# Decoder layer on 8 cores: rotary halves turned by transfers for six projection jobs, their sine products on GpSimd, and other idle matmuls in the prologue

**Profile.** The page is one execution under the profiler, slowest core; times in us unless marked ns, Lnnn a source line. Parts: engine busy times, 40 slices in busy tenths (PEclk is TensorE's granted clock), DMA queues, the critical chain, the costliest instruction groups (busy, mean ns, idle before and its releaser), DMA issues. The chain is left out here.

```text
span 209.5 us, 3514 instructions; the slowest of 8 cores (205.9 to 209.5 us)
## 1 busy us (share of the span) xinstructions
PE 193.5 (92%) x1293; PEld 125.7 (60%) x1293; DVE 149.6 (71%) x272; ACT 118.0 (56%) x208; POOL 103.1 (49%) x86
## 2 busy tenths in 40 slices
PE   7599989999999999999999999997899899987994
PEld 7467768745544546536464455575886444466993
DVE  3369946686989989979979978477967886026324
ACT  2258796897989676696466564441315376850020
POOL 7233566659476785774957654908030970001000
PEclk9958995999999999999999999999999999999999
DMA  5983265525404350510699900000000000000000
GB/s 93 249 222 73 57 150 116 136 61 120 21 0 105 75 125 6 119 31 7 147 239 305 325 38 0 0 3 0 0 3 0 3 0 0 3 0 3 0 2 13
DMA packets 8189, 14.94 MB, mean 71 GB/s; under 512 B 1931, under 2 KB 3083, under 8 KB 8012
## 3 DMA queue, kind: packets, MB, share of 16 engines
q1 hardware_dynamic: 8172, 14.72, 29.3%
HBM read 8.36 MB, written 0.07 MB: 40 GB/s over the span
## 5 line engine op out<-in xcount | busy, mean ns | idle before, releaser
L1185 ACT ACTIVATE probs<-bank 128x512 f32<-128x512 f32 x64 | 38.1, 599 | 21.8 <-PE bank L547 20.9
L906 DVE TENSOR_REDUCE mneg<-bank 128x1 fp32r<-128x512 f32 x64 | 42.2, 673 | 10.9 <-PE bank L518 10.7
L1300 POOL TENSOR_TENSOR psums<-psums,probs 128x512 f32<-128x512 f32 x32 | 43.4, 1358 | 11.5 <-ACT probs L1185 10.1
L546 PE MATMUL bank<-qaux,khaux 97*128 97x512 f32 x64 | 29.9, 467 | 2.0 <-ACT probs L1185 1.2
L554 PE MATMUL bank<-probs,vst 128*64 128x512 f32 x128 | 30.8, 604 | 0.0
L608 PE MATMUL bank<-onesb 128*128 128x128 bf16 x360 | 26.3, 233 | 1.2 <-DVE onesb L816 1.1
L1300 POOL TENSOR_TENSOR psums<-probs 128x512 f32<-128x512 f32 x16 | 20.4, 1276 | 13.2 <-ACT probs L1185 13.2
L518 PE MATMUL bank<-khaux,qaux 96*128 96x512 f32 x64 | 26.5, 422 | 0.4 <-DVE mneg L906 0.3
L547 PE MATMUL bank<-qfull,klohi 128*128 128x512 f32 x64 | 26.0, 406 | 0.0
L608 PEld LDWEIGHTS bank<-onesb 128*128 128x128 bf16 x360 | 23.6, 106 | 3.2 <-DVE onesb L816 1.1
L546 PEld LDWEIGHTS bank<-qaux,khaux 97*128 97x128 f32 x64 | 12.5, 195 | 20.4 <-issue 14.9
(11 more groups left out here) (194 smaller groups left out, 327.8 us busy)
## 6 DMA issues: line engine op xcount, KB each, us to landing
qfull<-qhi SPq DMA_DIRECT2D x16, 128.0 KB, 2.4
qfull<-qlo SPq DMA_DIRECT2D x16, 128.0 KB, 2.4
warena<-in_w SPq DMA_DIRECT2D x2, 1024.0 KB, 9.6
w2s<-in_w SPq DMA_DIRECT2D x1, 2048.0 KB, 17.2
qaux<-qhi SPq DMA_DIRECT2D x15, 128.0 KB, 2.3
cossin<-in_cos_sin SPq DMA_DIRECT2D x1, 512.0 KB, 7.3
warena<-in_rest_w SPq DMA_DIRECT2D x1, 512.0 KB, 9.1
prepw<-in_prep_w SPq DMA_DIRECT2D x1, 512.0 KB, 10.6
```

What stands on the lines that cost most here:

```text
L546: nc.tensor.matmul(STB[t % 2][:], khaux[0:MROW + 1, g, keys], qaux[0:MROW + 1, u], start=True, stop=False)
L906: nc.vector.tensor_reduce(mneg[:, n % 2, t:t + 1], MAXB[t % 2][:], AX.X, ALU.max, negate=True).then_inc(a_mx, 1)
L1185: nc.scalar.activation(probs[:, n % 4, t], STB[t % 2][:], ACT.Exp, scale=HD ** -0.5).then_inc(a_exp, 1)
L1300: ins = nc.gpsimd.tensor_tensor(sums, probs[:, n % 4, 0] if t == 1 else sums, probs[:, n % 4, t], ALU.add)
```

**Old kernel.**

| what | value |
|---|---|
| time, median of 3 runs | 210.51 us (210.47 to 210.6) |
| the profiled execution: time, span of its slowest core | 211.35 us, 209.5 us (core 1) |
| spans of cores 0 to 7 | 208.3, 209.5, 205.9, 207.0, 209.0, 207.9, 206.6, 207.3 us |
| mean granted TensorE clock of cores 0 to 7 | 0.975, 0.967, 0.992, 0.984, 0.967, 0.974, 0.983, 0.981 |
| core 1, busy over the span | TensorE 193.5, VectorE 149.6, ScalarE 118.0, GpSimd 103.1 us |
| core 1, 40 to 60 us, busy of 20 us | TensorE 19.24, VectorE 15.88, ScalarE 17.31, GpSimd 12.51 |
| core 1, 80 to 100 us, busy of 20 us | TensorE 20.00, VectorE 18.79, ScalarE 14.31, GpSimd 12.62 |

**Reference program.**

```python
# x: (2, 512, 128); one decoder block: attention, cross attention, attention + experts
h = layernorm(x)
q = (h @ Wq) 16 heads of 64;  k = (h @ Wk) 4 heads of 64;  v = (h @ Wv) 4 heads of 64
rotate_half(a) = concat([-a[32:64], a[0:32]])          # inside each head's 64
q = q * cos + rotate_half(q) * sin;  k = k * cos + rotate_half(k) * sin
attn = softmax(q @ k.T / 8 + slope[head] * (pos_k - pos_q))
x = x + (attn @ v) @ Wo
x = x + cross_attention(layernorm(x), ctx, mask)
x = x + msa(layernorm(x)); x = x + experts(layernorm(x))
```

**Change tried.** Jobs 4 to 9 no longer copy their halves out of the PSUM bank on ScalarE in four pieces. ScalarE copies the whole bank to SBUF once (`raw`), four transfers turn the halves, GpSimd multiplies by the sine, and the sum and the split come half a slot later. In the prologue idle matmuls are added behind the two events of the layer norm (18 and 16), 30 are put ahead of job 2's projection, and 26 instead of 14 follow job 3's.

```diff
+BY_DMA = 4
     for i, v in zip(range(4, len(JOBS)), (1, 2, 4, 5, 7, 9)):
-        put(v, 1, ("proj", i, 0), ("swap", i, 0))
-        put(v, 2, ("swap", i, 1))
+        put(v, 1, ("proj", i, 0), ("raw", i))
         put(v, 3, ("cos", i))
-        put(v + 1, 0, ("sin", i))
-        put(v + 1, 1, ("add", i))
-        put(v + 1, 2, ("hi", i))
-        put(v + 1, 3, ("lo", i))
+        put(v + 1, 1, ("sin", i))
+        put(v + 1, 3, ("add", i))
+        put(v + 2, 0, ("hi", i))
+        put(v + 2, 1, ("lo", i))
         if JOBS[i][0] == "k":
-            put(v + 2, 0, ("hi1", i))
-            put(v + 2, 1, ("lo1", i))
+            put(v + 2, 2, ("hi1", i))
+            put(v + 2, 3, ("lo1", i))
...
# sync engine
+            def turn_rows(i):
+                sp.wait_ge(a_raw, i - BY_DMA + 1)
+                sp.wait_ge(a_qk, i - 1)
+                for n in range(4):
+                    dst, src = slice(32 * n, 32 * n + 32), slice(32 * (n ^ 1), 32 * (n ^ 1) + 32)
+                    sp.dma_start(rope_s[dst, i % 2], qk[src, i % 2]).then_inc(a_turned[i % 2], 16)
...
             sp.dma_start(wos[:], wo_att).then_inc(s_wo, 16)
+            turn_rows(job_of(1, 1))
+            turn_rows(JOBS.index(("k", 1)))
             score_operands(job_of(1, 1))
...
-            for g in range(2, KV):
-                position_rows(g)
-                for p in range(2):
-                    score_operands(job_of(g, p))
+            position_rows(2)
+            turn_rows(job_of(2, 0))
+            turn_rows(job_of(2, 1))
+            score_operands(job_of(2, 0))
+            score_operands(job_of(2, 1))
+            position_rows(3)
+            for p in range(2):
+                turn_rows(job_of(3, p))
+                score_operands(job_of(3, p))
...
# tensor engine
                     i, turned = e[1:]
+                    if i == TURNED:
+                        keep_warm(30, ROWB)
...
                     if i == 3:
-                        keep_warm(14, ROWB)
+                        keep_warm(26, ROWB)
...
             keep_warm(49, MISC[1])
+            pe.wait_ge(s_stat, 1)
+            keep_warm(18, MISC[1])
+            pe.wait_ge(s_rstd, 1)
+            keep_warm(16, MISC[1])
             pe.wait_ge(s_w[0], 16)
...
# vector engine: the cosine product of jobs 4 to 9 waits for a_raw, their add for a_psin
-                elif kind == "sin" and e[1] != 2:
+                elif kind == "sin" and e[1] in (0, 1, 3):
...
# scalar engine
+                elif kind == "raw":
+                    i = e[1]
+                    b, before = turn(("proj", i, 0))
+                    act.wait_ge(a_misc[b], before + 1)
+                    act.wait_ge(a_lo[i - 2], 2 if JOBS[i - 2][0] == "k" else 1)
+                    act.wait_ge(a_hi, i - 1)
+                    nc.scalar.copy(qk[:, i % 2], MISC[b][:]).then_inc(a_raw, 1)
...
# gpsimd
+                elif kind == "sin" and e[1] >= BY_DMA:
+                    i = e[1]
+                    pool.wait_ge(a_turned[i % 2], 64 * ((i - BY_DMA) // 2 + 1))
+                    nc.gpsimd.tensor_tensor(rope_s[:, i % 2], rope_s[:, i % 2], sinT, ALU.mult).then_inc(a_psin, 1)
```

More of the change, by code:

```diff
@@ L310, in decoder_kernel @@
         a_first, a_swap, a_cos, a_sin, a_psin, a_qdirect = (sem(f"a_{n}") for n in ("first", "swap", "cos", "sin", "psin", "qdirect"))
-        a_qk, a_hi, a_khigh = sem("a_qk"), sem("a_hi"), sem("a_khigh")
+        a_qk, a_hi, a_khigh, a_raw = sem("a_qk"), sem("a_hi"), sem("a_khigh"), sem("a_raw")
+        a_turned = [sem(f"a_turned{i}") for i in range(2)]
         a_lo = [sem(f"a_lo{i}") for i in range(len(JOBS))]
-        a_qh, a_q = ([sem(f"{name}{i}") for i in range(len(JOBS))] for name in ("a_qh", "a_q"))
+        a_qh, a_q = ([sem(f"{name}{i}") if JOBS[i][0] == "q" else None for i in range(len(JOBS))] for name in ("a_qh", "a_q"))
         a_qaux = [sem(f"a_qaux{s}") for s in range(2)]
@@ L330, in decoder_kernel @@
         g_stat, g_rstd, g_nrm, g_pe, g_xT = (sem(f"g_{n}") for n in ("stat", "rstd", "nrm", "pe", "xT"))
-        g_gate, g_diag, g_mask, g_xm = (sem(f"g_{n}") for n in ("gate", "diag", "mask", "xm"))
+        g_diag, g_mask, g_xm = (sem(f"g_{n}") for n in ("diag", "mask", "xm"))
         e_w1, e_w2, e_w2hi, e_w2lo = (sem(f"e_{n}") for n in ("w1", "w2", "w2hi", "w2lo"))
@@ L866, in attention @@
                     mb = arrived(("proj", i, 0))
+                    if i >= BY_DMA:
+                        dve.wait_ge(a_raw, i - BY_DMA + 1)
+                    elif i >= TURNED:
+                        dve.wait_ge(a_swap, i - TURNED + 1)
                     if i >= TURNED:
-                        dve.wait_ge(a_swap, i - TURNED + 1)
                         dve.wait_ge(a_qk, i - 1)
                     nc.vector.tensor_tensor(rope_c[:, i % 2], mb[:], cosT, ALU.mult).then_inc(a_mfree[turn(("proj", i, 0))[0]], 1)
-                elif kind == "sin" and e[1] != 2:
+                elif kind == "sin" and e[1] in (0, 1, 3):
                     i = e[1]
@@ L879, in attention @@
                     else:
-                        if i in EARLY:
-                            dve.wait_ge(a_swap, i - TURNED + 1)
+                        dve.wait_ge(a_swap, i - TURNED + 1)
                         nc.vector.tensor_tensor(rope_s[:, i % 2], rope_s[:, i % 2], sinT, ALU.mult).then_inc(a_sin, 1)
@@ L886, in attention @@
                         dve.wait_ge(a_mfree[turn(("proj", i, 1))[0]], frees(("proj", i, 1)))
-                    elif i == 2:
-                        dve.wait_ge(a_psin, 1)
+                    elif i == 2 or i >= BY_DMA:
+                        dve.wait_ge(a_psin, 1 if i == 2 else i - BY_DMA + 2)
                     else:
```

**Outcome.** Run time went up by 1.8%.

| | before | after |
|---|---|---|
| time, median | 210.56 us | 214.75 us |
| ratio, 95% interval | | 1.0180 (1.0149 to 1.0210) |
| span of the slowest core in the profiled execution | 209.5 us | 212.9 us |
| span of the fastest core | 205.9 us | 209.6 us |

A forecast was written before the change was run, and what follows sets the result against it. Bounds: the prologue's chain to head 0's first scores, ScalarE (TensorE at half clock) around 30 to 37 us, TensorE from 60 us. Sum: 210.5 - 1.5 - 0.5 + 0.3, about 208.8 us, range 206.6 to 211.3.

The forecast's parts named there:

- the later sums and the transfers' latency cost about 0.3 us: Jobs 4 to 9: their sums coming later and the latency of the turning transfers add about 0.3 us.
- ScalarE's relief is worth 1.5 us: Six jobs lose 10 us of ScalarE work; only the first two fall where ScalarE binds, counted as 1.5 of 3.4 us.
- VectorE's forecast relief of 7 us: Jobs 4 to 9: VectorE loses six products of 1.18 us, 7 us, which GpSimd takes and has room for.
- the idle matmuls gain 0.5 us: Prologue: projections take some 2.9 us less, but 42 more idle matmuls precede the first scores; counted as 0.5 us gained.
- hold the full clock from 10 to 17 us: Prologue: idle matmuls fill the 2.44 us gap; if the clock then holds, projections start 0.235 instead of 0.43 us apart.
- The strongest way to slower: Idle matmuls push first scores back 1 to 1.5 us, half clock stays, ScalarE's relief buys nothing: 211.7 us; chance slower 0.24.

**Why the prediction was wrong.**

The prediction said 208.8 us, faster; measured were 214.75 us against 210.56.

**The step that failed is the price of lateness: "the later sums and the transfers' latency cost about 0.3 us".** The main cause of the slower time is that the queries of two of the six jobs come too late for the rough scores that read them first. On every core of the changed kernel TensorE waits 1.7 us at job 6, whose queries serve heads 8 and 9, and 1.2 to 1.8 us at job 8, which serves heads 12 and 13. Averaged over the cores, head 8's rough scores start 1.7 us later than before the change and head 12's 3.3 us later, and the spans are 3.1 us longer.

One part is the later place of the six jobs' sums, and in it one job. Put into the kernel before by itself, with no transfer and no product of these jobs on GpSimd, the later order takes 217.14 us (ratio 1.0275). With job 6 alone back at its old place it takes 211.51 us (1.0021). Not all of these 6 us are in the changed kernel: some came with a transfer of the instruction queue that starts elsewhere there (below), and with it moved away the later order takes 214.69 us (1.0164). Job 6 is the job with the least slack: its high part must land before head 8's rough scores. Half a slot later, its sum comes shortly ahead of a normalization in VectorE's order and takes 1.72 us instead of 0.67, because GpSimd works beside it. TensorE then waits 1.23 us for the normalization and 0.47 us for the high part, on every core of the changed kernel. I had treated the six jobs as one, and looked at busy shares where the distance to the first reader counts.

The Trainium skill, "SBUF — State Buffer", section "Who interferes with whom", says that a VectorE instruction with two inputs in SBUF contends with a GpSimd instruction that reads SBUF. By that rule the two tensors of the sum meet GpSimd's sums of the probabilities; the trace agrees, with 1.72 us beside them and 0.67 us without. A sum that begins just ahead of GpSimd's instruction isn't slowed: with the order alone changed, job 7's took 0.68 us.

**The larger part, by the one run that parts them in time, is the transfers' wait.** The four transfers of job 8 stood 4.4 us behind the position rows in the queue, which wait for earlier heads (raw copy done at 75.45, first issue at 79.83 us), VectorE's sum waited 1.90 us for GpSimd and TensorE 1.59 us for the maxima behind it. With three jobs' transfers put first the changed kernel took 212.59 us (1.0058 instead of 1.0180). So the order of one queue is worth about two thirds of the loss inside the changed kernel. The shares of both causes overlap and don't add up, since a wait that goes lets the next one show: with job 6 begun half a slot earlier as well, the kernel took 212.32 us (1.0037), with a new gap of 1.13 us. The intervals of these two overlap, so what job 6's place alone is worth in the changed kernel isn't shown.

**That ScalarE's relief is worth 1.5 us was not borne out.** The relief came (118.0 to 106.6 us busy), and ScalarE's idle time before the exponentials rose from 21.8 to 36.6 us; with the transfers put first and job 6 begun earlier the kernel was still not measurably faster than before (1.0037, 0.9999 to 1.0075). A gap of 1.0 to 1.5 us stood in it on every core, so what the relief is worth without any late wait stays open. VectorE's forecast relief of 7 us was 2.7: six products left it, but the ten sums grew from 8.2 to 11.2 us.

**That the idle matmuls gain 0.5 us was wrong in sign by themselves.** They did hold the full clock from 10 to 17 us, as said, but the first exponentials came hardly sooner (25.5 us on average, 25.6 before). Put into the kernel before by themselves they cost 0.7% (1.0073), and why isn't shown. In the changed kernel they help: without them it takes 218.75 us; averaged over the cores the spans are 4.0 us longer, and 3.7 us of that arise between the rough scores of heads 6 and 10. The traces show a reason: the idle matmuls move a 16 KB transfer of the instruction queue away from job 6's operands. Where it starts beside them, the second of job 6's transfers lands after 3.0 to 4.0 us, elsewhere after 2.3, on every core of all ten kernels traced. TensorE's wait for job 6 is then 1.1 to 2.1 us instead of 0.45, and the clock falls behind it on most cores. Moving that transfer by 30 fewer idle matmuls at the start, to a later time, brought the later order from 217.14 to 214.69 us (1.0275 to 1.0164). The Trainium skill, "Runtime: NRT & Kernel Launch", section "Instruction fetch mechanics", says that an engine's instructions are fetched in blocks of 16 KiB through a DMA queue of their own, mostly hidden. The sizes agree (11 transfers, 0.18 MB); that they are hidden holds here for TensorE's own stream, which in the kernel before has no wait over 0.35 us at these transfers' starts from 40 to 105 us, but not for the other transfers beside them.

The strongest way to slower that the prediction named was that the idle matmuls push the first scores back by 1 to 1.5 us on every core. That was not what happened: the first exponentials end at 25.0 to 25.9 us, for 24.7 to 26.5.

**What to carry to other kernels.**

When a step is moved later, look up for each instance how long its result lies before the first reader, and what stands next to it on the in-order engine that runs it: here one of six instances cost nearly the whole 6 us of the later order by itself. A wait of an in-order queue (transfers behind a wait for something unrelated) passes through every engine that depends on it, so order such a queue by when the data are ready. Measure a wait by what is left of it at the end: with the later order for all but job 6, 0.9 us of lateness at head 8 had shrunk to 0.1 us by the end of the kernel. When the number of instructions ahead of a critical transfer changes, look where the instruction queue's own transfers land.

**What the runs showed of the hardware.**

- With the order alone changed, two TensorE waits, of 1.24 us before the output projection and of 1.80 us before head 8's rough scores, were followed by a granted clock of 0.66 from 70 to 80 us (matmuls of 0.63 instead of 0.40 us). Where the second was 0.42 to 0.46 us, with 30 fewer idle matmuls at the start, seven of eight cores kept the full clock.
- A granted clock of 1.00 at the start of a trace can mislead. With 19 idle matmuls at the start the profile gives 1.00 from 10 to 17 us, while the projections on core 0 start 0.43 us apart up to 13.6 us, and 0.23 after it. Read it beside the distance between matmuls.
- A 16 KB transfer of the instruction queue that starts 0.3 to 1.0 us after a small operand transfer raises the landing of that one from 2.3 us to between 3.0 and 4.0; one that starts 3.2 us after it or later leaves it at 2.3.
- VectorE doesn't shrink by what is moved to GpSimd: products of 6.4 us left it (7.1 to 0.7), and 2.7 us of its busy time went.
